# Five changes of order in a recurrent gated block, on one core

### Which function is being tuned?

```python
xn  = layernorm(x)
q   = elu(heads(xn @ Wqk + bqk));  k = q           # 16 heads of 32
v   = heads(silu(xn @ Wv + bv))
u   = silu(xn @ Wu + bu)
o   = q @ (k^T @ v)                                # per head, no softmax
s   = (u * (layernorm(o) * ln_g + ln_b)) @ Wo + bo
g   = silu((silu(xn @ w_gate.T) * (xn @ w_up.T)) @ w_down.T)
out = x + s * g
```

### What was edited?

Five orders change; the work stays the same.

1. **Pair change.** In `up_blocks_before_v` DVE makes the third low part of x ahead of the T2 token sum. `project_v` of pair 1 waits for one low part less at its first two feature blocks, and for the old count at the third.
2. **Seven windows.** The low part of T1 of h goes from POOL to DVE (`h_sum_lo_first`, right behind the u sums of the next gate group). ACT makes T1's high part first, ahead of T3's. POOL makes T3's and T2's low parts, then the T4 sum and its low part.
3. **End.** The low parts of y of tile 1 go from DVE, where they stood between the last sums of f, to POOL, ahead of the residual sums.
4. **P1's copies.** In pair 0, ACT's snapshot for the next gate group goes from the next step into `h_his`, ahead of its last block.
5. **Start.** ACT copies Wv's first piece ahead of x's first two, POOL's Wv pieces go to other places among the powers, and DVE's goes behind the moments of the following blocks; `project_v_together` takes the low parts in the order 0, 2, 1 and then 3.

```diff
@@ h_sums (POOL)
-        H_SUMS = (T3, T1, T2, T4)
+        H_SUMS = (T1, T3, T2, T4)
...
                 pool.tensor_tensor(h_sum(T2), b22, h_sum(T1), ALU.subtract).then_inc(ht_sum, 1)
-                h_sum_los(C, range(0, 2))
+                h_sum_los(C, range(1, 3))
...
                 pool.tensor_tensor(h_sum(T4), h_sum(T2), b21, ALU.subtract).then_inc(ht_sum, 1)
-                h_sum_los(C, range(2, 4))
+                h_sum_los(C, range(3, 4))
@@ start (POOL, ACT, DVE)
-            wv_los(0, (0, 2))
+            wv_los(0, (0,))
             power(0, slice(2, 3))
+            wv_los(0, (2,))
+            power(0, slice(3, 4))
             wv_los(0, (3, 4))
-            power(0, slice(3, 4))
...
+            wv_his(0, range(0, 1))
             x_his(0, 0)
             x_his(0, 1)
-            wv_his(0, range(0, 5))
+            wv_his(0, range(1, 5))
...
-            wv_lo_second()
             x_moments(0, 2)
             x_moments(0, 3)
             x_normal_block(2)
-            x_moments(1, 0)
+            wv_lo_second()
             x_normal_block(3)
             x_los(0, range(2, 3))
+            x_moments(1, 0)
@@ end (POOL; taken out on DVE)
+            for m in range(NK):
+                pool.wait_ge(y_hi, NK + m + 1)
+                pool.tensor_tensor(y_part(xb_lo, xt_lo, 1)[:, m, :], y_block(1, m), f32(y_part(xb_hi, xt_hi, 1)[:, m, :]),
+                                   ALU.subtract).then_inc(y_split_pool, 1)
...
                 if n < NK:
                     s_take(0, n)
-                else:
-                    y_los(1, range(n - NK, n - NK + 1))
@@ P1's copies (ACT, h_his)
                 rounded(BLOCK_21, h_done, 3 * C + 2)
+                if meanwhile:
+                    meanwhile()
                 if not by_seven(C):
                     rounded(BLOCK_12, h_done, 3 * C + 3)
...
-                    snapshot(gate(p, c))
                     if p == 1:
+                        snapshot(gate(p, c))
                         h_sum_his(C - 1, range(0, 3))
...
-                    h_his(C, up(p, c))
+                    h_his(C, up(p, c), None if p or c == NCP - 1 else lambda: snapshot(gate(0, c + 1)))
@@ seven windows (DVE)
+            def h_sum_lo_first(C):
+
+                dve.wait_ge(ht_hi, 4 * (C - NCP) + 1)
+                dve.tensor_tensor(h_operand(1, T1), h_sum(T1), f32(h_operand(0, T1)), ALU.subtract)\
+                   .then_inc(ht_split_dve, 1)
...
                     u_sums(gate(p, c))
+                    if by_seven(C - 1):
+                        h_sum_lo_first(C - 1)
@@ pair change (DVE, PE)
                 c22(gamma, hb[:, BLOCK_22, :])
+                x_op_los(2)
                 token_sum_at_change(T2)
-                x_op_los(2)
...
-                    pe.wait_ge(x_split, 2 * NB + 3 + j)
+                    pe.wait_ge(x_split, 2 * NB + 2 + j)
...
+                    if p == 1 and k == 2:
+                        pe.wait_ge(x_split, 2 * NB + 3 + j)
```

More of the change, by code:

```diff
@@ L164, in build @@
         ht_split = sem("ht_split")
+        ht_split_dve = sem("ht_split_dve")
         f_final = sem("f_final")
@@ L194, in build @@
         y_split = sem("y_split")
+        y_split_pool = sem("y_split_pool")
         wo_hi = sem("wo_hi")
@@ L653, in _ @@
             sp.dma_start(residual(2), xT[:, :, 2 * TILE:3 * TILE]).then_inc(xt_loaded[2], 16)
-            sp.wait_ge(y_split, 2 * NK)
+            sp.wait_ge(y_split_pool, NK)
             sp.dma_start(residual(3), xT[:, :, 3 * TILE:4 * TILE]).then_inc(xt_loaded[3], 16)
@@ L1047, in gate_silus, with h_his @@
                 in_place(BLOCK_12, c12_done)
-            def h_his(C, gamma):
+            def h_his(C, gamma, meanwhile=None):
                 if C >= 1:
@@ L1123, in _ @@
                 snapshot(up(p, 0))
-                h_his(NCP * p, up(p, 0))
+                h_his(NCP * p, up(p, 0), None if p else lambda: snapshot(gate(0, 1)))
                 for c in range(1, NCP):
                     C = NCP * p + c
-                    snapshot(gate(p, c))
                     if p == 1:
+                        snapshot(gate(p, c))
                         h_sum_his(C - 1, range(0, 3))
@@ L1409, in up_blocks @@
                 if C > NCP:
-                    dve.wait_ge(ht_split, 4 * (C - NCP))
+                    dve.wait_ge(ht_split, 3 * (C - NCP))
                 c22(gamma, hb[:, BLOCK_22, :])
@@ L1672, in project_v_together @@
                 meanwhile()
[L1673 to L1681, removed]
+                for ks in ((0, 2, 1), (3,)):
+                    for b in blocks:
+                        for k in ks:
+                            if k == 1:
+                                pe.wait_ge(wv_split_dve, 1)
+                            else:
+                                pe.wait_ge(w_split, splits(0, (1, None, 2, 4)[k]))
+                            last = pe.matmul(bank[4 + b][:, :], x_of(xb_hi, b, k), wv_of(wop_lo, 0, k),
+                                             start=False, stop=k == NK - 1)
+                        if ks == (3,):
+                            last.then_inc(v_ready, 1)
             pe.wait_ge(ident_ready, 1)
@@ L1796, in project_down_by_seven @@
                         pe.wait_ge(wd_rest_loaded, 64 * (c + 1))
-                    if g_ == 0 and ho in H_SUMS:
-                        pe.wait_ge(ht_split, 4 * c + H_SUMS.index(ho) + 1)
+                    if g_ == 0 and ho == T1:
+                        pe.wait_ge(ht_split_dve, c + 1)
+                    elif g_ == 0 and ho in H_SUMS:
+                        pe.wait_ge(ht_split, 3 * c + H_SUMS.index(ho))
                     if g_ == 0 and n < 4 and c >= 1:
@@ L1853, in project_out @@
                     return
-                pe.wait_ge(y_split, NK * (t + 1))
+                if t == 1:
+                    pe.wait_ge(y_split_pool, NK)
+                else:
+                    pe.wait_ge(y_split, NK * t)
                 for m in range(NK):
```

### What did one profiled run look like?

The page is one execution under the profiler, slowest core; times in us unless marked ns, Lnnn a source line. Parts: engine busy times, 40 slices in busy tenths (PEclk is TensorE's granted clock), DMA queues, the critical chain, the costliest instruction groups (busy, mean ns, idle before and its releaser), DMA issues.

```text
span 697.7 us, 10368 instructions
## 1 busy us (share of the span) xinstructions
PE 685.6 (98%) x3624; PEld 565.3 (81%) x3624; DVE 493.8 (71%) x748; ACT 275.8 (40%) x477; POOL 337.3 (48%) x313
## 2 busy tenths in 40 slices
PE   8999999999999999989999999999999999999997
PEld 7878788888887888768888888888888888888786
DVE  6796364666579468796644366878797687869984
ACT  4578744244243433444356322224042313341330
POOL 4668779596788969781000004234050505134332
PEclk9999999999999999999999999999999999999999
DMA  7169987997847777460588875649585965724683
GB/s 241 47 218 340 354 288 248 309 393 264 300 162 263 253 250 266 166 210 1 192 298 289 305 237 159 234 144 353 159 311 174 369 218 165 271 64 159 251 312 122
DMA packets 99027, 163.25 MB, mean 234 GB/s; under 512 B 9888, under 2 KB 47008, under 8 KB 96160
## 3 DMA queue, kind: packets, MB, share of 16 engines
q1 hardware_dynamic: 98976, 162.58, 67.4%
HBM read 94.12 MB, written 68.43 MB: 233 GB/s over the span
## 4 chain that ended last, share of the span: by engine, by line
PE 81%; DVE 12%; issue 3%; POOL 2%; ACT 1%; DMA 0%; DVEq 0%; ACTq 0%; POOLq 0%
PE bank L1621 26%; PE bank L1622 25%; PE bank L1623 25%; PE bank L1819 2%; DVE hb L1400 1%; DVE hb L1341 1%; DVE f L1492 1%; PE bank L1751 1%; PE bank L1740 1%; DVE stats L1166 1%; PE bank L1638 1%; DVE h_lo L1404 1%; DVE ra L1509 1%; DVE ra L1218 1%; DVE xt_lo L1266 1%
## 5 line engine op out<-in xcount | busy, mean ns | idle before, releaser
L1621 PE MATMUL bank<-xt_hi,wop_hi 128*128 128x512 f32 x352 | 138.0, 392 | 0.2 <-DVE xt_lo L1266 0.2
L1623 PE MATMUL bank<-xt_hi,wop_lo 128*128 128x512 f32 x352 | 137.0, 389 | 0.0
L1622 PE MATMUL bank<-xt_lo,wop_hi 128*128 128x512 f32 x352 | 137.0, 389 | 0.0
L1621 PE MATMUL bank<-xb_hi,wop_hi 128*128 128x512 f32 x272 | 106.8, 393 | 1.1 <-ACT u L922 0.5
L1623 PE MATMUL bank<-xb_hi,wop_lo 128*128 128x512 f32 x272 | 105.9, 389 | 0.0
L1622 PE MATMUL bank<-xb_lo,wop_hi 128*128 128x512 f32 x272 | 105.9, 389 | 0.0
L739 POOL TENSOR_TENSOR hb<-hb 128x512 f32<-128x512 f32 x7 | 11.3, 1617 | 184.3 <-DVE hb L1423 184.3
L1055 ACT ACTIVATE h_hi<-hb 128x512 fp32r<-128x512 f32 x57 | 34.3, 631 | 136.7 <-DVE hb L1400 136.7
L1621 PEld LDWEIGHTS bank<-xt_hi,wop_hi 128*128 128x128 f32 x352 | 66.1, 188 | 15.2 <-DVE u L1324 0.9
L1621 PE MATMUL bank<-h_hi,wd 128*128 128x512 f32 x200 | 77.9, 390 | 0.1
L1622 PE MATMUL bank<-h_lo,wd 128*128 128x512 f32 x200 | 77.9, 389 | 0.0
(11 more groups left out here) (158 smaller groups left out, 1286.6 us busy)
## 6 DMA issues: line engine op xcount, KB each, us to landing
ops_dram<-wop_hi SPq DMA_DIRECT2D x60, 256.0 KB, 4.6
ops_dram<-wop_lo SPq DMA_DIRECT2D x60, 256.0 KB, 4.5
wop_hi<-ops_dram SPq DMA_DIRECT2D x60, 256.0 KB, 3.6
wop_lo<-ops_dram SPq DMA_DIRECT2D x60, 256.0 KB, 4.6
raw<-in_w_in SPq DMA_DIRECT2D x20, 512.0 KB, 4.3
wd<-seven_dram SPq DMA_DIRECT2D x7, 896.0 KB, 6.1
raw_down<-in_w_down SPq DMA_DIRECT2D x8, 512.0 KB, 5.7
q_dram<-rb SPq DMA_DIRECT2D x4, 1024.0 KB, 7.4
```

The source lines that it names most:

```text
L1621: pe.matmul(out, w[0], a[0], start=first, stop=False, skip_group_check=onto)
L1622: pe.matmul(out, w[0], a[1], start=False, stop=False, skip_group_check=onto)
L1623: return pe.matmul(out, w[1], a[0], start=False, stop=last, skip_group_check=onto)
```

### How fast was the old version?

| | |
|---|---|
| runs, us | 698.63, 698.85, 702.0; median 698.85 |
| profiled execution, us | 699.51 |
| its span (first to last instruction), us | 697.7 |
| PE busy | 685.6 us, 98%, 3624 matmuls |
| mean granted clock of PE | 0.997 of full speed |
| DVE, ACT, POOL busy | 71%, 40%, 48% |
| DMA | 163.25 MB, mean 234 GB/s |

### Did it help?

The edit saved 0.86% of the run time.

| | before | changed |
|---|---|---|
| median of the runs, us | 699.22 (7 runs, 696.84 to 702.0) | 693.23 (7 runs, 691.21 to 695.26) |
| ratio, 95% interval | | 0.9914, 0.9895 to 0.9933 |
| profiled execution, its span, us | 699.51, 697.7 | 692.08, 690.3 |
| mean granted clock of PE | 0.997 | 1.000 |

The change gains 0.86%, or 6.0 us; forecast were 692.5 and -6.35. The two profiled executions lie 7.4 apart.

What follows compares the result with a forecast made beforehand. TensorE works 98% of the span, so only holes in its matmul row can go: -4.2 - 2.2 - 1.2 + 0 + 1.25 = -6.35 from the profiled 699.51 gives 693.15, 692.5 on the runs' scale; range 690.2 to 696.3.

Steps and rivals of the forecast that it cites:

- Pair change, -4.2: At 311 to 318, DVE's low part of x ahead of the T2 sum removes PE's hole (2.7) and low clock (1.5).
- The restart that the upper bound counted: At the pair change, PE's restart behind the hole, added in the bound of -4.4.
- rival (d): Pair change's stall stays, because the low part meets POOL's Wv piece ahead of it: +4.2, so 696.7; chance 0.07.
- Seven windows, -2.2: In seven windows, PE's wait of 0.3 for T2's low part goes; T4's low part has 1.2 to spare.
- End, -1.2: At the end, with y's low parts on POOL, PE goes on from the transposes at 659.6 rather than 660.79.
- P1's copies, 0: At 225 and 286, PE's stops at ACT's copy, 0.5 in all, merge into the waits for u3: no gain.
- DVE's row is as long as before: At P1's copies, DVE's work through u2 and u3 keeps its length, so PE takes u3's operand at 227.22 regardless.
- rival (b): P1's copies gain their whole stops, because DVE comes to u3 sooner too: 691.5; chance 0.08.
- Start, +1.25: At the start, POOL's Wv low part blocks DVE's normalisation of block 1 (+0.98), and DVE's Wv low part adds 0.27.
- The whole-turn block: At the start, DVE's normalisation waits for POOL's whole subtraction, ending at 8.17 in place of 7.19: +0.98.
- Rival (a): The start isn't blocked and costs 0.25 or less, decided by 0.05 us: about 691.3; chance 0.20.
- Rival (e): A new hole at the start takes PE's clock to the 0.53 level and it stays: at most 703.7; chance 0.05.

Runs made afterwards that it cites:

- pair_only: The kernel before with the pair change alone (DVE's low part of x ahead of the T2 sum, and v's waits); ratio 0.9951.
- after_no_start: The changed kernel with the start as it was before, the other four parts kept; ratio 0.9901, median 692.8 us.
- start_block: The kernel before with one more POOL subtraction, on a buffer not in use yet, right behind the power of block 1; ratio 1.0002.
- seven_pool_order: The kernel before with only the T4 sum moved back in POOL's order in the seven windows, T1's low part staying on POOL; ratio 1.0017.
- p1_only: The kernel before with P1's copies earlier alone; ratio 0.9993.
- after_ln_moved: The changed kernel with the layer norm's moments and shifts of tiles 2 and 3 put behind the sums u2 and u3 in pair 0; ratio 0.9906.

### Why was the prediction right?

The time, 693.23, lies 0.7 from the 692.5 forecast. By its steps:

- **Pair change, -4.2:** right, -4.43 in the changed kernel, in pair_only and in after_no_start alike. The restart that the upper bound counted is in it. The order of the turns was as read from the earlier trace rows; rival (d) is out. What the step left out is that the low clock, 1.5 of it, doesn't follow the hole in every execution. Of the 93 executions of the kernel before that were timed beside the experiments, 25 had a mean clock of 0.999 or more (median 698.2) and 68 a lower one (median 700.8); all 7 of the changed kernel had 0.999 or more. start_block's trace has the hole and no low clock, and is 2.1 faster there than the kernel before.
- **Seven windows, -2.2:** right, -2.01 and alone -1.65, with DVE first by the hair that was read. One number behind it was wrong: in the changed kernel T4's low part (422.02) has 0.6 of room, to nine matmuls behind 420.61, and not 1.2, since POOL's two instructions have ACT's copy between them. seven_pool_order showed that T4, not T2, is what needs the move to DVE in the new order.
- **End, -1.2:** right, -1.20 and alone -1.19, and nothing came back.
- **P1's copies, 0:** right in sum (+0.10; alone +0.15) by luck, and not as argued. "DVE's row is as long as before" was wrong. At 286 the stop fell away by 0.65, toward rival (b). At 217 to 227, 0.75 were lost, since POOL, which comes to its work at other times with the earlier copies, was first at 209 and again at 224.76, and DVE's row ahead of u3 was late. p1_only, which has no other part, loses the same 0.73 there; after_ln_moved shows that the loss reaches u3 through DVE's small instructions. Why the earlier copies turn the order at 209 is not shown.
- **Start, +1.25:** wrong, -0.36 in the profiled execution. The step that failed is "POOL finds its first low part of Wv ready at about 6.6": the load landed at 6.8 and the low part began at 7.54. The whole-turn block behind that step is right (start_block), and the changed kernel has it at 11.19, where it costs PE little. What the part costs or gives depends on something the prediction didn't price, Wv's copy standing ahead of x's on ACT: -0.36 to +0.79 in five traces, by when the load lands. Rival (a), 0.25 or less, is what happened in the changed kernel's trace, though POOL lost its place by a late load and not by the 0.05 named there.
- **Rival (e):** PE's clock stayed at its higher level at the start.

So three terms that make up nearly all of the gain were each right within 0.25, with the mechanisms as forecast. That the time lies as near as 0.7 is luck beside that: the start's wrong +1.25 is partly met by what the prediction knew nothing of. Against the profiled executions alone the forecast was 1.1 short of the -7.4. The runs' -6.0 has the low clock of some executions in it, and the kv stops, which change from one execution to the next by more than any of the small parts is worth.

### What carries over to other kernels?

A wait that looks like "DVE is slow" may be DVE waiting its turn behind a POOL instruction: give the turn to the low part that PE needs first, and look at what else changes its turn when an engine comes to its next work sooner. Where a sum and its low part stand on one engine and the high part on another, count the way there and back, and keep other work between them. A copy that waits for a transfer should not stand ahead of copies whose data are there already; and for parts worth under 0.3%, compare the places in the traces, since the runs can't tell them.

### What did the runs show of the hardware that was not expected?

In rows of 128 matmuls with 32 columns each, whose starts are some 7 ns apart, PE can stop with no cause that the profile names: 0.3 to 2.5 us in the second kv sum of pair 1, in different executions. After the longest, PE ran at its lower clock for about nine matmuls, so one place moved the kernel by 3.7 us between two traces (after_ln_moved against the kernel before: 2.2 in the stop, 1.5 in the clock). Given out in lots of 32 between full matmuls, that stop went in all three runs that had the lots. The row alone doesn't make the stop: it comes ahead of the 126th matmul of this row in all eleven traces without lots, and ahead of the 113th of pair 0's first row in eleven of fourteen, while the second row of pair 0, the same in form, has none in the eleven. So the place in PE's list counts too. That PE outruns its own instructions is a likely reading, but only argued, since no view shows it.

The lower clock didn't follow every stop of this length: it followed the stop of 1.80 in pair_only, but at the pair change PE idled 2.0 in start_block and came back at a clock of 1.00, where p1_only idled 2.2 and had eight matmuls at half pace.
